# Two trips through DRAM against 32x32 transposes on VectorE, in a blocked triangular inverse

## The diff under test

`a_diag` goes to `sub_a` by one VectorE transpose of 32x32 blocks (`spread_blocks`), whose input is read with a repetition that makes the two copies; `sub_x` goes to `xinv` by four such transposes (`gather_inverses`). The layout in the partitions is now the block's place first and the pair of even or odd inside it, the matrix `eye` is laid out to fit, and the substitution goes from the last column down with rows of the blocks. The four DMA groups and their DRAM tensors are gone. `finish_decays` of the next step moves behind `gate_output`.

```diff
--- before.py
+++ after.py
@@ -176,10 +176,6 @@
         inv_rowsv = inv_rows.rearrange("p (g h s) -> p g h s", g=QUADS, h=2)
-        scr_a = nc.dram_tensor("scr_a", (PARTS, QB, HALF, HALF), F32).ap()
-        scr_x = nc.dram_tensor("scr_x", (PARTS, QB, HALF // 2, 2, HALF), F32).ap()
-
-
         s_const, s_x, s_gin = sem("s_const"), [sem(f"s_x_in{h}") for h in range(2)], sem("s_gin")
         s_wraw, s_whi, s_wlo = sem("s_wraw"), sem("s_whi"), sem("s_wlo")
         s_zraw, s_zhi, s_zlo = sem("s_zraw"), sem("s_zhi"), sem("s_zlo")
@@ -208,10 +204,11 @@
         s_ad = sem("s_ad")
         s_a21 = sem("s_a21")
         s_p = sem("s_p")
-        s_aout, s_ain = sem("s_aout"), sem("s_ain")
+        s_at = sem("s_at")
+        s_eye = sem("s_eye")
         s_xfree = sem("s_xfree")
         s_sub = sem("s_sub")
-        s_xout, s_xin = sem("s_xout"), sem("s_xin")
+        s_xt = sem("s_xt")
         s_z = sem("s_z")
         s_zs = sem("s_zs")
         s_vt, s_vtc = sem("s_vt"), sem("s_vtc")
@@ -280,7 +277,7 @@
             sp.dma_start(w_tap[1][:], io["w_tap"][1]).then_inc(s_wt_in[1], 16)
             sp.dma_start(wz_raw[:], io["w_z"][0]).then_inc(s_zraw, 16)
             sp.dma_start(w_out[0][:], io["w_out"][0]).then_inc(s_wo[0], 16)
-            sp.dma_start(sub_x[:].rearrange("p c t -> p (c t)"), io["eye"]).then_inc(s_ain, 16)
+            sp.dma_start(sub_x[:].rearrange("p c t -> p (c t)"), io["eye"]).then_inc(s_eye, 16)
 
             def counts(n):
 
@@ -291,7 +288,7 @@
                     "next": value(n.lin(1, 1)), "second": value(n.lin(1, 2)),
                     "conv": value(n.lin(UNITS, UNITS)), "out": value(n.lin(4, -4)) if n.at_least(2) else 0,
                     "step": value(n.lin(1)),
-                    "sub": value(n.lin(SUBS, SUBS)), "x_out": value(n.lin(32, 32)),
+                    "x_out": value(n.lin(QB, QB)),
                 }
 
             def tail_loads():
@@ -323,17 +320,9 @@
                 if not last:
                     tail_loads()
 
-                sp.wait_ge(s_sub, at["sub"])
-                for par in range(2):
-                    sp.dma_start(scr_x[:, :, :, par].rearrange("g b c t -> (g b) c t"),
-                                 sub_x[par * 64:par * 64 + 64]).then_inc(s_xout, 16)
-                sp.wait_ge(s_xout, at["x_out"])
-                sp.wait_ge(s_xfree, at["x_out"])
-                for b in range(QB):
-                    sp.dma_start(xinv[b * HALF:(b + 1) * HALF, :, b * HALF:(b + 1) * HALF],
-                                 scr_x[:, b].rearrange("g c a t -> (c a) g t")).then_inc(s_xin, 16)
+                sp.wait_ge(s_xt, at["x_out"])
                 if last >= 1:
-                    sp.dma_start(sub_x[:].rearrange("p c t -> p (c t)"), io["eye"]).then_inc(s_ain, 16)
+                    sp.dma_start(sub_x[:].rearrange("p c t -> p (c t)"), io["eye"]).then_inc(s_eye, 16)
                 else:
                     sp.wait_ge(s_zlo, NK)
                     sp.dma_start(b1c, io["b1"]).then_inc(s_tl, 16)
@@ -355,7 +344,7 @@
 
         @block.gpsimd
         def _(pool):
-            nc.gpsimd.memset(xinv[:], 0.0).then_inc(s_xfree, 32)
+            nc.gpsimd.memset(xinv[:], 0.0).then_inc(s_xfree, 1)
             for tile in (a21[0], a21[1]):
                 nc.gpsimd.memset(tile[:], 0.0).then_inc(s_zero, 1)
             nc.gpsimd.memset(sqsum[:], 0.0).then_inc(s_zero, 1)
@@ -367,16 +356,17 @@
 
             def substitute(n):
 
-                pool.wait_ge(s_ain, n.lin(48, 48))
-                for s in range(HAND if n.last() else HALF - 1):
-                    c, r = s // 2 + 1, HALF - 1 - s
-                    a_col = sub_a[:, s:s + 1, s + 1:].broadcast_to([P, c, r])
-                    x_row = sub_x[:, 0:c, s:s + 1].broadcast_to([P, c, r])
-                    if s:
-                        pool.wait_ge(s_sub, n.lin(SUBS, 2 * s))
-                    nc.gpsimd.tensor_tensor(sub_t[:, 0:c, 0:r], a_col, x_row, ALU.mult).then_inc(s_sub, 1)
-                    pool.wait_ge(s_sub, n.lin(SUBS, 2 * s + 1))
-                    nc.gpsimd.tensor_tensor(sub_x[:, 0:c, s + 1:], sub_x[:, 0:c, s + 1:], sub_t[:, 0:c, 0:r],
+                pool.wait_ge(s_eye, n.lin(16, 16))
+                pool.wait_ge(s_at, n.lin(1, 1))
+                for k in range(HAND if n.last() else HALF - 1):
+                    c, row = HALF - 1 - k, HALF // 2 - 1 - k // 2
+                    a_row = sub_a[:, c:c + 1, 0:c].broadcast_to([P, k // 2 + 1, c])
+                    x_col = sub_x[:, row:, c:c + 1].broadcast_to([P, k // 2 + 1, c])
+                    if k:
+                        pool.wait_ge(s_sub, n.lin(SUBS, 2 * k))
+                    nc.gpsimd.tensor_tensor(sub_t[:, row:, 0:c], a_row, x_col, ALU.mult).then_inc(s_sub, 1)
+                    pool.wait_ge(s_sub, n.lin(SUBS, 2 * k + 1))
+                    nc.gpsimd.tensor_tensor(sub_x[:, row:, 0:c], sub_x[:, row:, 0:c], sub_t[:, row:, 0:c],
                                             ALU.subtract).then_inc(s_sub, 1)
 
             def period(n, before=None, two=None):
@@ -524,23 +514,6 @@
                 nc.scalar.activation(inv1, sums_bank[:], ACT.Ln, bias=eps6).then_inc(s_ln, 1)
                 act.wait_ge(s_ln, n.lin(1, 1))
                 nc.scalar.activation(inv1, inv1, ACT.Exp, scale=-0.5).then_inc(s_rn, 1)
-
-            def blocks_out(n):
-
-                act.wait_ge(s_ad, n.lin(2, 2))
-                if n.at_least(1):
-                    act.wait_ge(s_ain, n.lin(48))
-                nc.scalar.dma_start(scr_a.rearrange("g b s t -> (b s) g t"),
-                                    a_diag[:].rearrange("p h r q t -> p (h r q) t")).then_inc(s_aout, 16)
-
-            def blocks_in(n):
-
-                act.wait_ge(s_aout, n.lin(16, 16))
-                if n.at_least(1):
-                    act.wait_ge(s_sub, n.lin(SUBS))
-                for par in range(2):
-                    nc.scalar.dma_start(sub_a[par * 64:par * 64 + 64].rearrange("p s t -> p (s t)"),
-                                        scr_a.rearrange("g b s t -> (g b) (s t)")).then_inc(s_ain, 16)
 
             def silu_z(n, u):
                 act.wait_ge(s_z, n.lin(4, u + 1))
@@ -615,13 +588,11 @@
                     silu_z(before, 1)
                 silu(n, 4)
                 silu(n, 5)
-                blocks_out(n)
                 if n.at_least(1) and not n.at_least(2):
                     decays(1, range(EARLY, 3 * QUADS))
                 if before is not None:
                     silu_z(before, 2)
                     silu_z(before, 3)
-                blocks_in(n)
                 if before is not None:
                     copy_first(before)
                 silu(n, 6)
@@ -762,16 +733,16 @@
                 dve.wait_ge(s_wt, 1)
                 nc.vector.tensor_scalar(wsum[:, 4:6], wsum[:, 2:4], -1.0, None, ALU.mult).then_inc(s_wt, 1)
 
-            def substitute(n, subs):
-
-                for s in subs:
-                    c, r = s // 2 + 1, HALF - 1 - s
-                    a_col = sub_a[:, s:s + 1, s + 1:].broadcast_to([P, c, r])
-                    x_row = sub_x[:, 0:c, s:s + 1].broadcast_to([P, c, r])
-                    dve.wait_ge(s_sub, n.lin(SUBS, 2 * s))
-                    nc.vector.tensor_tensor(sub_t[:, 0:c, 0:r], a_col, x_row, ALU.mult).then_inc(s_sub, 1)
-                    dve.wait_ge(s_sub, n.lin(SUBS, 2 * s + 1))
-                    nc.vector.tensor_tensor(sub_x[:, 0:c, s + 1:], sub_x[:, 0:c, s + 1:], sub_t[:, 0:c, 0:r],
+            def substitute(n, cols):
+
+                for k in cols:
+                    c, row = HALF - 1 - k, HALF // 2 - 1 - k // 2
+                    a_row = sub_a[:, c:c + 1, 0:c].broadcast_to([P, k // 2 + 1, c])
+                    x_col = sub_x[:, row:, c:c + 1].broadcast_to([P, k // 2 + 1, c])
+                    dve.wait_ge(s_sub, n.lin(SUBS, 2 * k))
+                    nc.vector.tensor_tensor(sub_t[:, row:, 0:c], a_row, x_col, ALU.mult).then_inc(s_sub, 1)
+                    dve.wait_ge(s_sub, n.lin(SUBS, 2 * k + 1))
+                    nc.vector.tensor_tensor(sub_x[:, row:, 0:c], sub_x[:, row:, 0:c], sub_t[:, row:, 0:c],
                                             ALU.subtract).then_inc(s_sub, 1)
 
             def final_substitution(n):
@@ -821,11 +792,28 @@
                 dve.wait_ge(s_dec, n.lin(3, 3))
                 dve.wait_ge(s_kqn, n.lin(8, 8))
                 if n.at_least(1):
-                    dve.wait_ge(s_aout, n.lin(16))
+                    dve.wait_ge(s_at, n.lin(1))
                 for half, kq in ((0, kq1v), (1, kq2v)):
                     nc.vector.tensor_tensor(
                         a_diag[:, half], kq[:, :, 1, 0:HALF].unsqueeze(1).broadcast_to([P, REP, QUADS, HALF]),
                         dec[:, :, :, 2 * half * HALF:(2 * half + 1) * HALF], ALU.mult).then_inc(s_ad, 1)
+
+            def spread_blocks(n):
+
+                dve.wait_ge(s_ad, n.lin(2, 2))
+                if n.at_least(1):
```

(30 more changed lines are left out.)

## What the kernel has to compute

```python
def step(state, ts):
    q_t, k_t, v_t, g_t, b_t = ts
    state = state * g_t[..., None, None]
    kv_mem = jnp.einsum('bhk,bhkv->bhv', k_t, state)
    delta = b_t[..., None] * (v_t - kv_mem)
    state = state + jnp.einsum('bhk,bhv->bhkv', k_t, delta)
    o_t = jnp.einsum('bhk,bhkv->bhv', q_t, state)
    return (state, o_t)
_, core = lax.scan(step, state0, (qs, ks_, vs, ge, bs_))
```

## The kernel as it stood

| | |
|---|---|
| time, median of 3 runs | 856.14 us (849.0 to 865.08) |
| profiled execution | 853.53 us, span 851.7 us |
| TensorE matmul busy | 744.6 us (87%) |
| VectorE busy | 612.2 us (72%) |
| ScalarE busy | 507.0 us (60%) |
| GpSimd busy | 515.9 us (61%) |
| granted TensorE clock, mean | 0.938 |
| GpSimd, substitution (L377, L379) | 170.2 + 180.4 us |
| DMA | 119794 packets, 50.39 MB, 104656 packets under 512 B |

### Its profile

The page is one execution under the profiler, slowest core; times in us unless marked ns, Lnnn a source line. Parts: engine busy times, 40 slices in busy tenths (PEclk is TensorE's granted clock), DMA queues, the critical chain, the costliest instruction groups (busy, mean ns, idle before and its releaser), DMA issues. The chain is left out here.

```text
span 851.7 us, 16981 instructions
## 1 busy us (share of the span) xinstructions
PE 744.6 (87%) x5330; PEld 599.5 (70%) x5330; DVE 612.2 (72%) x1220; ACT 507.0 (60%) x907; POOL 515.9 (61%) x1030
## 2 busy tenths in 40 slices
PE   5977899599989998999798989998989998773788
PEld 4545487578777777787777777877777877662468
DVE  4959568479777876788677878686867885429783
ACT  3776667285838484857485757574838575221662
POOL 3504838683868586858684868486848583593200
PEclk9988999799999998999999999998989999877979
DMA  3102130404050404041413132313220319100001
GB/s 113 42 0 63 26 100 14 112 15 112 0 124 12 111 10 114 12 111 18 105 26 98 22 102 33 90 26 97 50 73 14 88 29 317 33 0 0 2 0 50
DMA packets 119794, 50.39 MB, mean 59 GB/s; under 512 B 104656, under 2 KB 109008, under 8 KB 119376
## 3 DMA queue, kind: packets, MB, share of 16 engines
q1 hardware_dynamic: 84176, 37.37, 17.1%
q10 hardware_dynamic: 35584, 12.59, 7.2%
HBM read 40.51 MB, written 9.44 MB: 59 GB/s over the span
## 5 line engine op out<-in xcount | busy, mean ns | idle before, releaser
L800 DVE SCALAR_TENSOR_TENSOR arena<-bank,w_tap,arena 128x504 f32<-128x504 f32 (+2 forms) x384 | 255.7, 728 | 58.2 <-ACT arena L496 55.5
L377 POOL TENSOR_TENSOR sub_t<-sub_a,sub_x 128x126 f32<-128x126 f32 (+22 forms) x476 | 170.2, 358 | 164.6 <-DMA sub_a<-scr_a 122.5
L379 POOL TENSOR_TENSOR sub_x<-sub_x,sub_t 128x126 f32<-128x126 f32 (+22 forms) x476 | 180.4, 379 | 37.3
L1038 PE MATMUL bank<-x_hi,w_split 128*128 128x512 f32 x512 | 196.1, 432 | 4.4 <-POOL w_split L366 3.8
L1038 PEld LDWEIGHTS bank<-x_hi,w_split 128*128 128x128 f32 x512 | 102.0, 199 | 40.5 <-DVE arena L800 13.4
L1187 PE MATMUL bank<-w_out,core 128*128 128x256 f32 x512 | 125.0, 394 | 5.0 <-DVE attn L886 2.6
L1187 PEld LDWEIGHTS bank<-w_out,core 128*128 128x128 f32 x512 | 99.1, 196 | 21.7 <-DVE attn L886 3.0
L496 ACT ACTIVATE arena<-bank,w_tap 128x512 f32<-128x512 f32 x128 | 85.6, 687 | 40.8 <-PE bank L1038 40.6
L1038 PE MATMUL bank<-x_lo,w_split 128*128 128x512 f32 x256 | 104.4, 408 | 0.0
L1038 PE MATMUL bank<-x_hi,wz_split 128*128 128x512 f32 x256 | 92.6, 414 | 2.9 <-DVE arena L800 2.2
L395 POOL TENSOR_TENSOR sqsum<-sqsum,osq 128x1024 f32<-128x1024 f32 x32 | 76.3, 2385 | 15.9 <-DVE sub_x L774 12.9
(11 more groups left out here) (152 smaller groups left out, 1400.0 us busy)
## 6 DMA issues: line engine op xcount, KB each, us to landing
w_raw<-in_w_qkv SPq DMA_DIRECT2D x16, 512.0 KB, 5.7
sub_a<-scr_a ACTq DMA_DIRECT2D x32, 256.0 KB, 4.3
w_out<-in_w_out SPq DMA_DIRECT2D x16, 257.0 KB, 5.3
wz_raw<-in_w_z SPq DMA_DIRECT2D x16, 256.0 KB, 4.2
sub_x<-in_eye SPq DMA_DIRECT2D x16, 256.0 KB, 3.3
scr_a<-a_diag ACTq DMA_DIRECT2D x16, 256.0 KB, 3.7
scr_x<-sub_x SPq DMA_DIRECT2D x32, 128.0 KB, 2.9
xinv<-scr_x SPq DMA_DIRECT2D x64, 64.0 KB, 2.5
```

The lines of the kernel that those rows point to most:

```text
L377: nc.gpsimd.tensor_tensor(sub_t[:, 0:c, 0:r], a_col, x_row, ALU.mult).then_inc(s_sub, 1)
L379: nc.gpsimd.tensor_tensor(sub_x[:, 0:c, s + 1:], sub_x[:, 0:c, s + 1:], sub_t[:, 0:c, 0:r], ALU.subtract).then_inc(s_sub, 1)
L800: ins = nc.vector.scalar_tensor_tensor(out, pre, w_tap[n.slot][:, blk * TAPS + tap:blk * TAPS + tap + 1], out, ALU.mult, ALU.add)
L1038: ins = mm(out, split[:, a, col(kc)], x[:, kc, x_cols], start=(k == 0), stop=(k == len(terms) - 1))
```

## On the chip

Run time went up by 6.6%.

The changed kernel took 911.29 us (910.34 to 911.61, 4 runs) against 857.59 us of the kernel before; the ratio is 1.066, with a 95% interval of 1.058 to 1.074. It is slower by 54 us. The DMA packets fell from 119794 to 17138, so the DRAM trips are gone, and the time still rose.

The account below looks back on a forecast made before the run. TensorE was taken to bound the sixteen head steps, stopped by waits for the inverse. From 856 us: minus 36 (DMA waits), plus 5 (VectorE delay), minus 5 (shorter end) gave 820 us, 8 times in 10 between 802 and 850.

Parts of the forecast that it names:

- the DRAM waits would go: First solve matmul's 36.3 us idle in 10 waits for the DMA into xinv; expected to go nearly whole.
- 5 us for the end: After the head steps: a shorter way to the last solve, taken as 5 us off.
- GpSimd would start its substitution some 7 us earlier: GpSimd no longer waits for sub_a from DRAM (8.2 us each), so each substitution starts some 7 us earlier.
- The price of a transpose: On VectorE: spread 1.25 us, four gathers 0.7 us each; 4.1 us per step, 65 us in all.
- the way to the other side: Long strides triple transpose cost to 12 us per step; VectorE needs 44 us, kernel about 896; slower by over 2%: 0.10.
- it still fits: VectorE's 32 us of a step become 36 us with the transposes, within a step of 39.2 us.
- I charge 0.3 us per step, 5 us: Part of the transposes' time delays what TensorE waits for, the gather standing ahead of the last convolution; 5 us in all.

## Looking back

### Why the prediction was wrong

**The outcome and its main cause.** The forecast was 820 us, the kernel took 911.3 us, against 857.6 us before. VectorE's five transposes per step take 6.3 us (100.5 us in all) and stand, in VectorE's fixed order, ahead of work for which TensorE waits: the last convolution, and above all the addition that empties the PSUM bank into which the first solve matmul (the multiplication by the inverses) writes. TensorE stood idle for 64.0 us ahead of that matmul and 28.7 us ahead of the wz projection, which needs the last convolution, in place of 36.3 us for the DMA. Cutting the transposes to a small part, with the order kept, brought 106 us back (804.9 us); moving just the addition ahead of the spread, with no work taken away, brought 39 us back (872.4 us).

**That the DRAM waits would go: right, and somewhat undersized.** The prediction took 36 us for the waits and 5 us for the end. With the trips gone and the transposes cut the kernel took 804.9 us, 53 us under the kernel before, though some 18 us of transposing were left in it. How much of that comes from `finish_decays`, which moved too, was not parted. The 5 us at the end were there only with the transposes cut: from the last transpose of the norms to the end it is 159.4 us before, 154.1 us with the transposes cut and 161.1 us in the changed kernel. That GpSimd would start its substitution some 7 us earlier is right if counted from the blocks: it began 10.0 us after they were formed in a step before and 2.0 us after in the changed kernel. It brought nothing there, since the blocks themselves came later: GpSimd waited 144.1 us for them in all, against 122.5 us for the DMA before.

**The price of a transpose: too low by a third.** The prediction took one measured transpose (256 elements in 0.445 us) and reckoned 1.25 us for the spread and 0.7 us for each gather, 65 us in all. One duration can't part a fixed time from a time per element, as the prediction did, but the estimate held: that is what they took with neighbouring elements, 1245 and 693 ns. As the change writes them, reading elements 128 bytes apart takes 1927 ns and writing them 512 bytes apart 1088 ns, 100.5 us in all. The strides had been named as the way to the other side, at three times the price and for another reason, a VectorE that is full. They were not needed for a loss: at the predicted price, with neighbouring elements on both sides (which puts the values in wrong places), the kernel took 876.3 us, 1.6 to 2.5% more than the kernel before. The price is 35 of the 91 us between forecast and result. By the Trainium skill, page "SBUF — State Buffer", section "Door 1: The DMA port swizzle", accesses that stay in one 16-byte line run at full bandwidth and each crossing to a new line pays. The runs agree as far as they go: strides of 128 and 512 bytes cost 0.67 and 0.77 ns per element more than neighbouring elements of 4 bytes; strides between were not tried.

**The step that failed: "it still fits" and "I charge 0.3 us per step, 5 us".** The prediction compared VectorE's busy time with the length of a step, 36 us in 39.2 us, and took nearly all of the transposes' time as hidden. In the changed kernel VectorE is busy for 38.9 us of a step of 47.3 us (420.4 to 467.7 us), so it was not full there either. Its idle time lies elsewhere in the step, 3.80 us of it in the wait for TensorE that comes after the solve, and work ahead of the handover can't use idle time behind it. The measured charge was 106.4 us for 82.8 us of transposing that the cut took away, 1.3 us per us, where the prediction had 5 us for 65. Even at the predicted price per transpose it was 71 us for 46.6 us (876.3 us against 804.9 us). The prediction had named the gather ahead of the last convolution; it had not named the addition. The trace of before showed it: in one of its steps, 38.8 us long (356.12 to 394.90 us), the solve began 0.1 us after the first addition had ended (365.00 us + 0.69, solve at 365.80).

**Why more than one to one.** When TensorE had stood idle for 4.76 us its granted clock came back at 0.53, and the sixteen solve matmuls took 3.75 us; in the step of the kernel before that began at 356.12 us, at clock 1.00, they took 2.02 us. Over the whole kernel that group was busy for 54.9 us (402 ns each), and for 31.2 us (275 ns each) with the addition moved. In the kernel before, the DMA waits had done the same in part (337 ns each). The excess came together with a growth of TensorE's own busy time. From the kernel with the transposes cut to the one with neighbouring elements there are 46.6 us more of transposing and 71.4 us more of time, an excess of 24.8 us, and the same 5330 matmuls took 754.7 us in place of 722.8, at a mean granted clock of 0.920 in place of 0.962. From there to the changed kernel there are 36.2 us more of transposing, 35.0 us more of time, and 756.0 us of matmul at 0.923: the clock was lost already, and the price is one to one. That the clock makes up the whole excess was not tested by itself.

**Rivals that fell.** GpSimd's substitution took 20 us more than before (370 against 351 us), but as much in the kernel with both transposes cut, which took 804.9 us. That VectorE was full in sum is ruled out by the 39 us that came back from a move alone. `finish_decays` moved too; it was not tried by itself. TensorE's matmuls waited 4.9 us in all for work on the `decay` tile, which it writes, against 5.3 us before, and the kernel that was 53 us faster than before has it in the new place as well, so it is not what made the changed kernel slower.

### What to carry to other kernels

Before giving an engine more work, look not at its busy share but at what it does next: find the instruction behind the new work for which another engine waits, and measure how long before its use it ends. Where that was 0.1 us, the time put ahead of it was paid in full here (59 us for 55.7 us of gather), and TensorE's stops were paid again in clock; moving one such handover ahead of part of the new work was worth 39 us. None of the kernels tried with right values was faster than the one before; the best took 872.4 us. Take the cost of a transpose only from one with the same strides, and read a wait called "issue" by the time of the semaphores in the code, not as nothing.

### What the runs showed of the hardware

- VectorE's 32x32 transposes of 4-byte elements, with neighbouring elements on both sides, took 693 ns for 512 and 1245 ns for 1024 elements per partition, 1.08 ns for each further element. The first was over 32 partitions, the second over 128. The transpose of the norms, 256 elements over 128 partitions, took 445 ns, so from 256 to 512 it was 0.97 ns each. The Trainium skill, page "Vector Engine (DVE) Microarchitecture Reference", section 3.8, says that the transposing array sustains one element per cycle per lane; two slopes this close together agree with a steady rate, and the length of a cycle is in none of these rows.
- Reading elements 128 bytes apart added (1927 - 1245) / 1024 = 0.67 ns per element, writing them 512 bytes apart (1088 - 693) / 512 = 0.77 ns. The same strided read took 2033 ns in the kernel with the gather cut, 5% more; why was not tried.
- A transpose of one 32x32 block (32 elements per partition, written 512 bytes apart) still took 218 ns, so the cut transposes kept 17.7 of their 100.5 us.
- The same 5330 matmuls kept TensorE busy for 722.8 us at a mean granted clock of 0.962 and for 756.0 us at 0.923.
- The same substitution, with the same sizes but running from the last column down, took GpSimd 370 us in place of 351. Which of the new addresses makes it slower was not tried.
